# Weighing the values two units behind their scores in an attention kernel with a gated feed-forward

### What is the reference?

```python
def attention(x, wq, wkv_a, wkv_b, wo, kv_norm_scale):      # x: 1 x 2048 x 256
    q = (x @ wq).reshape(b, s, H, QH)                       # H = 16, QH = NOPE 128 + ROPE 64
    q_nope, q_pe = q[..., :NOPE], q[..., NOPE:]
    kva = x @ wkv_a
    ckv, k_pe = kva[..., :LORA], kva[..., LORA:]            # LORA = 64
    ckv = ckv * rsqrt(mean(ckv * ckv) + EPS) * kv_norm_scale
    kv = (ckv @ wkv_b).reshape(b, s, H, NOPE + VD)          # VD = 128
    k_nope, v = kv[..., :NOPE], kv[..., NOPE:]
    q_pe, k_pe = rope(q_pe, cos, sin), rope(k_pe, cos, sin)
    scores = (concat(q_nope, q_pe) @ concat(k_nope, k_pe).T) * QH ** -0.5
    attn = softmax(where(causal, scores, lowest))
    return (attn @ v).reshape(b, s, H * VD) @ wo

xn = layernorm(x)
s = attention(xn, ...)
g = silu(ffn(xn, gate_w, up_w, down_w, gate_s, up_s, down_s))
out = x + s * g
```

### Which lines change?

Three things change. First, TensorE weighs unit `u - LAG` with `LAG = 2` where it weighed unit `u - 1`, and normalising follows at the same distance; the loops run on by a turn. Second, `prob12` is held twice, and the exponentials of parts 1 and 2 wait for the low halves of unit `u - 2` where they waited for those of unit `u - 1`; part 0 waits as before. Third, `cosT` and `sinT` are held once: a group's tables are loaded in the turn after the second rope step of the group before, ahead of that turn's second transpose, where they were loaded in the turn ahead of their use, behind it. `wkv_b` is loaded straight into `wkvs` and scaled in place, and `wkv_sb` is gone. `pT0`, `pT12`, `hl0` and `hl12` are held twice as before.

```diff
 HALF = NT // 2
+LAG = 2
 PU = 2 * HALF
...
 
-TABLES_AT = {u: (int(name[0][4]), name[1]) for u in range(NU) for name in steps_at(u)
-             if not isinstance(name, str) and name[0].startswith("rope") and name[0].endswith(".0")}
+TABLES_AT = {}
+for u in range(NU):
+    for name in steps_at(u):
+        if not isinstance(name, str) and name[0].startswith("rope") and name[0].endswith(".1"):
+            n = NG * name[1] + GROUP_ORDER.index(int(name[0][4])) + 1
+            if n < NG * PAIRS:
+                TABLES_AT[u + 1] = GROUP_ORDER[n % NG], n // NG
 POOL = Steps(POOL_SETUP + [name for u in range(NU) for name in [("low", u)] + steps_at(u)])
...
 
-        cosT = ab("cosT", [P, 2, BANK])
-        sinT = ab("sinT", [P, 2, BANK])
+        cosT = ab("cosT", [P, BANK])
+        sinT = ab("sinT", [P, BANK])
         q_pe = ab("q_pe", [P, BANK])
...
         wqT = ab("wqT", [P, 2, KE, P])
-        wkv_sb = ab("wkv_sb", [LORA, KVW])
         wkvs = ab("wkvs", [P, KVW])
...
         prob0 = ab("prob0", [P, W0])
-        prob12 = ab("prob12", [P, W12])
+        prob12 = ab("prob12", [P, 2, W12])
         hl0 = ab("hl0", [P, 2, 2 * W0], F16)
...
         x_loaded = [sem(f"x_loaded{n}") for n in range(NG)]
-        consts_loaded, tables_loaded = sem("consts_loaded"), [sem("tables_loaded0"), sem("tables_loaded1")]
+        consts_loaded, tables_loaded = sem("consts_loaded"), sem("tables_loaded")
         wq_loaded, wkv_loaded, wo_loaded = sem("wq_loaded"), sem("wkv_loaded"), sem("wo_loaded")
...
             w1 = width(u, 1)
-            return (prob0[:], prob12[:, 0:w1], prob12[:, w1:W12])[m]
+            return (prob0[:], prob12[:, u % 2, 0:w1], prob12[:, u % 2, w1:W12])[m]
 
...
             return 16 * (u // 2 + 1)
-
-        def lo_count(u, m):
-            return POOL.after(("low", u)) if m == 0 else 2 * u + m
-
-        def lo_sem(m):
-            return pool_done if m == 0 else lo_dve
 
...
                 sp.dma_start(wq_sb[:], wqv[:, :, pair * QW:(pair + 1) * QW]).then_inc(wq_loaded, 16)
-                sp.dma_start(wkv_sb[:], wkv_b[:, pair * KVW:(pair + 1) * KVW]).then_inc(wkv_loaded, 16)
+                sp.dma_start(wkvs[0:LORA, :], wkv_b[:, pair * KVW:(pair + 1) * KVW]).then_inc(wkv_loaded, 16)
 
...
                 n = group_no(g, pair)
-                if n >= 2:
-                    before = GROUP_ORDER[(n - 2) % NG], (n - 2) // NG
+                if n >= 1:
+                    before = GROUP_ORDER[(n - 1) % NG], (n - 1) // NG
                     sp.wait_ge(pool_done, POOL.after((f"rope{before[0]}.1", before[1])))
-                sp.dma_start(cosT[:, n % 2, :], cosT_in[:, query_cols(g)]).then_inc(tables_loaded[n % 2], 16)
-                sp.dma_start(sinT[:, n % 2, :], sinT_in[:, query_cols(g)]).then_inc(tables_loaded[n % 2], 16)
+                sp.dma_start(cosT[:], cosT_in[:, query_cols(g)]).then_inc(tables_loaded, 16)
+                sp.dma_start(sinT[:], sinT_in[:, query_cols(g)]).then_inc(tables_loaded, 16)
 
...
             load_tables(3, 0)
+            swap(3, 0)
             load_tables(0, 0)
-            swap(3, 0)
             swap(0, 0)
+            load_tables(2, 0)
             for u in range(NU):
                 pair, k = divmod(u, PU)
                 turn_first(u)
                 for name in jobs_at(u - 1):
                     if name[0].startswith("pe"):
                         swap(int(name[0][2:]), name[1])
+                if u in TABLES_AT:
+                    load_tables(*TABLES_AT[u])
                 turn_rest(u)
-                if u + 1 in TABLES_AT:
-                    load_tables(*TABLES_AT[u + 1])
                 if pair < PAIRS - 1 and k == 0:
                     sp.wait_ge(slot_ready, after("ready", ("wabs", pair)))
-                    sp.wait_ge(pool_done, POOL.after(("wkvs", pair)))
+                    sp.wait_ge(pool_done, POOL.after(("wpe_lo", pair)))
                     load(pair + 1)
...
             pe_eng.wait_ge(dve_freed, SETUP.count["dve"])
-            for u in range(-1, NU + 1):
+            for u in range(-1, NU + LAG):
                 if u + 1 < NU:
                     scores(u + 1, 0)
                     scores(u + 1, 1)
-                if u >= 1:
-                    weigh(u - 1, 0)
+                if u >= LAG:
+                    weigh(u - LAG, 0)
                 if u + 1 < NU:
                     scores(u + 1, 2)
-                if u >= 1:
-                    weigh(u - 1, 1)
-                    weigh(u - 1, 2)
+                if u >= LAG:
+                    weigh(u - LAG, 1)
+                    weigh(u - LAG, 2)
                 for name in jobs_at(u):
...
                 act.wait_ge(max_ready, 2 * u + 1 + m // 2)
-                if u >= 1:
-                    act.wait_ge(lo_sem(m), lo_count(u - 1, 2 if m == 1 and u % HALF == 0 else m))
+                if m == 0 and u >= 1:
+                    act.wait_ge(pool_done, POOL.after(("low", u - 1)))
+                elif m > 0 and u >= 2:
+                    act.wait_ge(lo_dve, 2 * (u - 2) + 2)
                 r = (2 * u + m // 2) % 4
...
             keys_lo(3)
-            for u in range(-1, NU + 2):
-                if u >= 2:
-                    normalise(u - 2)
+            for u in range(-1, NU + LAG + 1):
+                if u >= LAG + 1:
+                    normalise(u - LAG - 1)
                 if u + 1 < NU:
...
                 else:
-                    free = ((slot_ready, after("ready", ("wkvT", pair - 1))),) if pair > 0 else ()
-                    run((name, pair), tt(wkvs[0:LORA, :], wkv_sb[:], scale_sb[:].to_broadcast([LORA, KVW]), ALU.mult),
-                        (wkv_loaded, 16 * (pair + 1)), (consts_loaded, 64), *free)
+                    run((name, pair), tt(wkvs[0:LORA, :], wkvs[0:LORA, :], scale_sb[:].to_broadcast([LORA, KVW]), ALU.mult),
+                        (wkv_loaded, 16 * (pair + 1)), (consts_loaded, 64))
 
...
                     done = ((queries_split, n - 1),) if 2 <= n < 4 else ()
-                    run((name, pair), tt(turned, q_pe[:], cosT[:, n % 2, :], ALU.mult), (act_freed, after("act", (f"pe{g}", pair))),
-                        (tables_loaded[n % 2], 32 * (n // 2 + 1)), *done)
+                    run((name, pair), tt(turned, q_pe[:], cosT[:], ALU.mult), (act_freed, after("act", (f"pe{g}", pair))),
+                        (tables_loaded, 32 * (n + 1)), *done)
                 elif i == 1:
-                    run((name, pair), tt(q_swap[:], q_swap[:], sinT[:, n % 2, :], ALU.mult), (swapped, 64 * (n + 1)))
+                    run((name, pair), tt(q_swap[:], q_swap[:], sinT[:], ALU.mult), (swapped, 64 * (n + 1)))
                 else:
                     run((name, pair), tt(turned, turned, q_swap[:], ALU.add))
 

```

### What does the profiler show before the change?

One profiled execution on the slowest core, in us unless ns is written; L12 is line 12 of the kernel. 1 busy time (PEld: TensorE's weight loads), 2 busy tenths in 40 slices (PEclk: granted clock), 3 DMA queues, 4 the chain that ended last, 5 costly groups with the idle time before them and its releaser, 6 DMA issues.

```text
span 1208.1 us, 26429 instructions
## 1 busy us (share of the span) xinstructions
PE 1006.8 (83%) x10576; PEld 859.9 (71%) x10576; DVE 828.0 (69%) x1359; ACT 720.4 (60%) x1033; POOL 655.2 (54%) x448
## 2 busy tenths in 40 slices
PE   6665888888888888798888878888798987888998
PEld 5554767777777766677767767677677776777887
DVE  6755766876677777777787668777867687583234
ACT  1336666666667666666666566666766676673222
POOL 3837466745665466655674566465736664531232
PEclk7877998998899999999999899999999899898999
DMA  5038899998999989989999899999989899994001
GB/s 153 18 60 172 153 159 185 189 170 166 176 186 158 180 181 163 177 165 182 176 171 168 167 177 171 169 176 180 183 163 172 171 177 198 164 176 97 1 19 53
DMA packets 600042, 184.92 MB, mean 153 GB/s; under 512 B 574960, under 2 KB 586864, under 8 KB 599920
## 3 DMA queue, kind: packets, MB, share of 16 engines
q1 hardware_dynamic: 595440, 182.57, 81.0%
q10 hardware_dynamic: 4480, 0.66, 0.3%
HBM read 30.09 MB, written 2.10 MB: 27 GB/s over the span
## 4 chain that ended last, share of the span: by engine, by line
PE 29%; DMA 21%; DVE 16%; SPq 14%; POOL 14%; issue 3%; ACT 1%; ACTq 0%; POOLq 0%
DMA pT<-hl 16%; PE s_ps L637 9%; PE s_ps L535 7%; POOL hl L1097 6%; PE slot_ps L535 5%; DVE part_max L937 5%; SPq L478 5%; DMA sinT<-sinT_dram 4%; DVE hl L946 4%; SPq L465 4%; SPq L471 4%; POOL pe L1097 4%; PE o_ps L653 2%; POOL q_swap L1097 2%; PE o_ps L535 1%
## 5 line engine op out<-in xcount | busy, mean ns | idle before, releaser
L807 ACT ACTIVATE prob<-s_ps,neg_max 128x1024 f32<-128x1024 f32 (+7 forms) x384 | 327.6, 864 | 288.8 <-DVE neg_max L940 139.8
L1097 POOL TENSOR_TENSOR hl<-prob,hl 128x1024 f16<-128x1024 f32 x128 | 274.9, 2148 | 262.5 <-ACT hl L743 255.5
L937 DVE TENSOR_REDUCE part_max<-s_ps 128x1 f32<-128x1024 f32 (+7 forms) x256 | 245.2, 987 | 213.7 <-PE s_ps L637 202.8
L653 PE MATMUL o_ps<-v,pT 128*128 128x65 f16 x2176 | 238.2, 197 | 153.6 <-DMA pT<-hl 150.1
L653 PEld LDWEIGHTS o_ps<-v,pT 128*128 128x128 f16 x2176 | 206.9, 98 | 169.3 <-DMA pT<-hl 165.1
L743 ACT ACTIVATE hl<-prob 128x1024 f16<-128x1024 f32 (+7 forms) x384 | 294.9, 804 | 0.0
L946 DVE TENSOR_TENSOR hl<-prob,hl 128x1024 f16<-128x1024 f32 (+7 forms) x256 | 248.9, 1011 | 0.4 <-ACT hl L743 0.4
L654 PE MATMUL o_ps<-v,pT 128*128 128x64 f16 x2176 | 238.2, 198 | 0.0
L655 PE MATMUL o_ps<-v,pT 128*128 128x65 f16 x2176 | 237.1, 195 | 0.0
L655 PEld LDWEIGHTS o_ps<-v,pT 128*128 128x128 f16 x2176 | 209.0, 102 | 0.0
L654 PEld LDWEIGHTS o_ps<-v,pT 128*128 128x128 f16 x2176 | 208.0, 99 | 0.0
(11 more groups left out here) (196 smaller groups left out, 2007.9 us busy)
## 6 DMA issues: line engine op xcount, KB each, us to landing
cosT<-cosT_dram SPq DMA_DIRECT2D x32, 256.0 KB, 3.5
sinT<-sinT_dram SPq DMA_DIRECT2D x32, 256.0 KB, 3.9
q_swap<-q_pe SPq DMA_DIRECT2D x128, 64.0 KB, 2.0
pT<-hl SPq DMA_TRANSPOSE x256, 4.9
wq_sb<-in_L_attn_wq_dram SPq DMA_DIRECT2D x8, 384.0 KB, 4.5
acc<-in_L_attn_x_dram SPq DMA_DIRECT2D x4, 512.0 KB, 6.5
wo_sb<-in_L_attn_wo_dram SPq DMA_DIRECT2D x8, 256.0 KB, 3.3
x_in<-in_L_attn_x_dram SPq DMA_DIRECT2D x1, 2048.0 KB, 8.3
```

Of the source, the lines that this page charges most:

```text
L653: nc.tensor.matmul(whole, pT[:, b, :], v[:, kb, 0:LORA + 1], start=(m != 1 and b == 0), stop=False)
L807: nc.scalar.activation(prob_of(u, m), score_bank(u, m), ACT.Exp, bias=neg_max[:, r:r + 1]).then_inc(exp_done, 1)
L937: nc.vector.tensor_reduce(part_max[:, u % 2, m:m + 1], src, AX.X, ALU.max).then_inc(part_done, 1)
L1097: return lambda: nc.gpsimd.tensor_tensor(dst, a, b, op)
```

### How fast was the old version?

| | |
|---|---|
| three executions | 1222.77, 1220.86, 1214.34 us; median 1220.86 us |
| profiled execution, its own time | 1209.94 us |
| span of the profile | 1208.1 us |
| mean granted TensorE clock | 0.933 of full speed |
| PE busy | 1006.8 us (83%) |
| PEld busy | 859.9 us (71%) |
| DVE busy | 828.0 us (69%) |
| ACT busy | 720.4 us (60%) |
| POOL busy | 655.2 us (54%) |
| DMA, mean over the span | 153 GB/s, 184.92 MB |

### What happened to the run time?

Faster: a run takes 8.1% less time than it did.

The change makes the kernel faster: 1120.0 us median of four runs (1116.5 to 1127.2) against 1220.9 us (1214.3 to 1222.8), a ratio of 0.919 with a 95% interval of 0.913 to 0.925. The profiled execution took 1120.7 us, with a span of 1118.9 us against 1208.1 us.

The account below looks back on a forecast made before the run. The prediction took the transposes as the nearest limit: 194 instead of 175 GB/s gives 98 us at best over eight head pairs. It took some 60 us of that: 1220.9 - 60 = about 1160 us, range 1105 to 1205.

Parts of the forecast that it names:

- The bound: Main stage, transposes: at 194 instead of 175 GB/s a head pair takes 113.3 us, not 125.6; eight pairs give 98 us at best.
- The 3.2 us: SP's transposes, in the one stretch issued without a pause: about 3.2 us for each transpose.
- The discount: Last step of the sum: some 60 us taken of the 98 us at best, giving about 1160 us.
- each swap: SP's queue: it still stops in order behind each swap of the rope columns; no size of its own.
- the five banks: Scores, maxima and exponentials still share five banks; a reason for taking less than 98 us, no size of its own.
- a unit hangs over the end: End of the kernel: one more unit hangs over; a reason for taking less than 98 us, no size of its own.
- three waits: TensorE for pT (136.6 us) and POOL for the sine table (137.6) go; ScalarE for VectorE's low half (73.1) mostly goes.
- the waits overlap: Main stage: the three waits overlap and the bytes moved stay the same, so they can't all come back.
- The other side: Transposes wait for later weighing, pT held twice: DMA idle half a microsecond in 128 units, about 1285 us; slower 0.07.

### Why was the prediction right, and where its size was short?

**The main cause of the measured gain.** The change closed the pauses in SP's DMA queue, so that the same transposes went through at a higher rate. The spans of the two profiled executions differ by 89.2 us. From the start of SP's first transpose to the end of its last, the stage took 1011.3 us before and 923.7 us after, 87.6 us less. In it, the pauses between issues, short ones included, fell by 121.3 us, and the issues themselves took 33.7 us longer. The same sums for all these kernels:

| kernel | SP between issues | SP issuing | stage | time |
|---|---|---|---|---|
| before | 177.9 us | 833.4 us | 1011.3 us | 1220.9 us |
| one unit behind, all else changed | 154.1 us | 834.8 us | 988.9 us | 1190.6 us |
| two units behind, nothing else changed | 127.8 us | 860.7 us | 988.5 us | 1187.0 us |
| all but the doubled prob12 | 58.7 us | 867.0 us | 925.7 us | 1128.4 us |
| the whole change | 56.6 us | 867.1 us | 923.7 us | 1120.0 us |

The second and third kernel show that the pauses alone do not give the time: the third has 26 us less of them and 26 us more of issuing, and the same stage. What counts is how long the queue takes for the same transposes in all.

That this queue is the limit after the change, and not just busy, is shown by taking work from it alone: with 9 of a unit's 34 blocks not transposed, and all instructions of the engines kept, the kernel took 1045.6 us. TensorE's clock is no rival: its mean granted share of full speed (2.4 GHz) in the stage rose from 0.94 to 0.96, and TensorE's busy time there fell from 844.9 to 820.7 us, 24.2 us, where the stage became 87.6 us shorter.

**The bound held.** The prediction took the data rate of the one stretch without pauses, 194 GB/s, against 175 GB/s of a whole head pair, and had 113.3 us for a pair that took 125.6 us, 98 us less for eight pairs. After the change the stage runs at 191 GB/s and a DMA share of 1.07, and 16 units in the middle take 115.0 us, where they took 126.4 us. That a stretch of 19.4 us stood for the limit so closely is in part luck: after the change, slices of 28 us of the main stage lie between 178 and 211 GB/s. The 3.2 us that the prediction read for each transpose did not enter its sum; after the change the medians are 2.0 us for `hl0` and 3.3 us for `hl12`.

**The discount was wrong.** The step that missed is the last of the sum: of the 98 us it took some 60 us, since the queue would still stop behind each swap, the five banks are shared, and a unit hangs over the end. The spans of the two profiled executions differ by 89.2 us, which is 91% of 98. (The medians differ by 100.9 us, more than the 98 us at best, but the profiled execution before was 10.9 us under its median.) None of the three reasons cost much. The swaps are still issued behind a wait, but between 100 and 960 us the pauses of over 0.2 us are 20.3 us in all, and none of them ends at a swap. The queue comes to the swaps late rather than early: POOL now waits 43.0 us for the swapped columns. The loop through the five banks is not the limit, since the same loop runs at 104.1 us a pair when 9 of a unit's 34 transposed blocks are left out. And the unit that hangs over the end is not seen in the time: from SP's last transpose to the end of the span it is 118.3 us before and 115.7 us after. So 1160 us was 40 us too high, and the time lies 15 us above the lower end of the range, 1105 us.

**The waits, one by one.** The prediction took three waits away whole or nearly so. TensorE's wait for pT fell from 136.6 to 35.6 us and POOL's for the sine table from 137.6 to 35.7 us, so about a quarter of each is left. Eight table waits remain in the stretch from 100 to 960 us, up to 6.2 us long, one in each head pair and each for the group whose table is asked for at most one unit ahead of its use. POOL's 43.0 us for the swapped columns are new, and the prediction has no such wait. ScalarE's wait for VectorE's low half went too, but this was worth little: with `prob12` held once, the wait returned with 63.3 us and the kernel took 1128.4 us, 8.4 us more than the whole change, and the intervals of the two ratios overlap.

**The two main parts need each other.** The distance alone took 34 to 36 us off (1187.0 us). The early tables and the doubled `prob12` without the distance took some 30 to 32 us off (1190.6 us). Together they took 101 us off, more than the sum. The prediction said that the waits overlap; it did not say what that means for the parts. With the distance alone, POOL's wait for the table grew from 132.2 to 176.4 us (from 100 to 950 us in both), and ScalarE's wait for POOL from 28.6 to 114.2 us: the next late thing held the units up. Without the distance TensorE's wait for pT stayed at 116.6 us. Either one leaves 127 us or more between the issues of the queue, where both leave 56.6 us.

**The other side did not happen.** The way to a slower kernel was that a transpose would wait for a weighing that now stands behind the next unit's scores, since pT is still held only twice. It is seen once at any length: a pause of 7.3 us near 111 us, in the first units, ends when the weighing of unit 1 is done. The 12 other pauses of over 0.2 us between 100 and 960 us are 13 us together.

**What stays open.** Whether the rate is held by SP's issuing or by the 16 DMA engines behind it. In the full queue both are busy: SP issues without a pause, and the DMA share is 1.07. A kernel that leaves out blocks takes work from both. Whether the doubled `prob12` is worth anything is open too: it is at most some 8 us.

### What carries over to other kernels?

When several waits overlap and no engine is full, look for the stream with the largest work of its own (here the queue of transposes), measure its rate in a stretch where it does not pause, and take the whole difference as the first estimate of the gain if the change shortens every large wait in front of it. Here that difference was 98 us, and the spans of the two profiled executions differ by 89.2 us; what was left of the waits stood in front of engines that were not the limit. Try such parts together before judging one of them, since each alone won some 30 us and both 101. Where a sum of waits is given back by a new one (here 159.6 us for `hl` to be emptied), that new wait names the next limit.

### What did the runs show of the hardware?

The transposes run as packets of 256 bytes: without 1134 blocks of 128 x 128 in float16 (9 in each of 126 units) there are 145151 packets and 37.16 MB less, 128 packets for each block of 32 KB. The page's line of the kernel without these blocks, to be held against the 600042 packets and 184.92 MB of the kernel after:

```profile
DMA packets 454891, 147.76 MB, mean 141 GB/s; under 512 B 429809, under 2 KB 441713, under 8 KB 454769
```

With the queue full, all DMAs together moved 191 GB/s, most of it transposes from SBUF to SBUF (128 units of 34 blocks of 32 KB are 142.6 of the 184.9 MB). The Trainium skill's page "Advanced Engine Details and Errata", section "X-Bar Transpose (TRN2)", expects 350 to 400 GB/s of transposing DMAs. This case's trace does not agree: 191 GB/s at a DMA share of 1.07, so for these transposes from SBUF to SBUF the measurement decides.

The time that SP takes for an issue is no constant. A transpose of the same `hl0` took between 1.3 and 3.9 us of SP in the kernel after, and one of `hl12` between 2.4 and 5.4 us.
